# One opening part of 512 tokens instead of two halves, earlier attention dots, centring on TensorE and sums on GpSimd in an eight-core transformer-like block

### What is the reference?

```python
# x (8, 2048, 128), adj (8, 2048, 2048); k = 64; C = 32 blocks
h = layernorm(x); Whc = (h @ W).reshape(B, C, k, F)
e = leaky(Whc @ a, 0.2)
scores = softmax(blocks(adj) * e[..., None, :], -1)
out = scores @ Whc
y = leaky(out @ W1 + b1, 0.01); y = leaky(y @ W2 + b2, 0.01); y = y @ W3 + b3
z = y + out
x = x + (z - mean(z)) / sqrt(var(z) + eps) * ln_g + ln_b

n = layernorm(x); w = softmax(mean(n, axis=0) @ Wr + br)        # per position, 8 experts
h = relu(bn1(einsum('bfd,edh->bfeh', n, W1) + b1))
h = relu(bn2(einsum('bfeh,ehk->bfek', h, W2) + b2))
x = x + einsum('bfed,fe->bfd', einsum('bfeh,ehd->bfed', h, Wo) + bo, w)
```

### What does the change do?

- Group 0 is one part of 512 tokens. The part numbers are then the group numbers, and attention uses three PSUM banks (F0, F1, F2); before, two of its uses borrowed the banks of L2.
- `fdot` of groups 2 and 3 is done at the start, into a corner of the bank Z1, and ScalarE copies the results to SBUF (`dots`); `weigh` of those groups reads that copy.
- The columns of `W3` and the vector `b3` are centred on TensorE (a matmul with `centre`, which is 1/128 minus the identity), as is `W`. With every summand of z centred, `gain` needs no mean: it is one multiplication of 512 elements that reads z as soon as it is there, instead of four instructions of 128 with the mean as a scalar.
- The sums over `e1t` are done as two additions on GpSimd and a shorter reduce on DVE. The low parts of the router's weights take two instructions fewer.
- x of group 0 is loaded ahead of its transposed copy, and batch-norm vectors come with the later weights.
- The lists of stages of all four engines are new.

```diff
-PARTS = ((0, 0, 2), (0, 2, 4), (1, 0, 4), (2, 0, 4), (3, 0, 4))
-X1N_ON_DVE = (0, 1)
+PARTS = ((0, 0, 4), (1, 0, 4), (2, 0, 4), (3, 0, 4))
+X1N_ON_DVE = (0,)
...
-        USES = ((F[0], "a0 c0 r0 a3 c3 r2"), (F[1], "z0 z2 z3 z4"), (F[2], "a1 c1 c2 r1 a4 c4 r3"), (Z2[:, 0, :], "z1 L2.0"),
-                (Z2[:, 1, :], "a2 L2.1"))
+        USES = ((F[0], "a0 c0 r0 a2 c2 r2"), (F[1], "z0 z1 z2 z3"), (F[2], "a1 c1 r1 a3 c3 r3"))
...
+            sp.dma_start(tok_in[0][:, 0:GB * P], tok[0][:, 0:GB * P]).then_inc(s.x0_landed, 16)
             sp.dma_start(xt[0][:, :], xt_in[0]).then_inc(s.xt0_landed, 16)
-            sp.dma_start(tok_in[0][:, 0:GB * P], tok[0][:, 0:GB * P]).then_inc(s.x0_landed, 16)
...
-                    pe.transpose(W_PSUM[:, 0:P], wt_c[:, :], ident[:, :])
+                    pe.matmul(W_PSUM[:, 0:P], wt_c[:, :], centre[:, :], start=True, stop=True)
...
+                if name == "ends":
+                    pe.wait_ge(s.pack_landed, 16)
+                    pe.wait_ge(s.w_ready, 1)
+                    pe.matmul(W3_PSUM, w3t, centre[:, :], start=True, stop=True)
+                    pe.matmul(B3_PSUM, b3, centre[:, :], start=True, stop=True).then_inc(s.ends_done, 1)
...
-                        mm = pe.matmul(bank("a", i)[:, b * P:b * P + 1], xt[g][:, columns(b)], wa_col[:, :], start=True, stop=True)
+                        to = bank("a", i)[:, b * P:b * P + 1] if g < 2 else DOTS_PSUM[:, (g - 2) * GB + b:(g - 2) * GB + b + 1]
+                        mm = pe.matmul(to, xt[g][:, columns(b)], wa_col[:, :], start=True, stop=True)
...
+                if name == "dots":
+                    act.wait_ge(s.fdot_done, len(PARTS))
+                    act.activation(late_dots[:, :], DOTS_PSUM, ACT.Copy).then_inc(s.dots_ready, 1)
...
+                if name == "centre":
+                    dve.tensor_scalar(centre[:, :], ident[:, :], 1.0 / P, None, ALU.subtract).then_inc(s.centre_ready, 1)
...
-                    dve.wait_ge(s.aggr_b_done, i + 1)
-                    for b in range(chunks.start, chunks.stop):
-                        done = dve.scalar_tensor_tensor(gained[g % 2][:, b, :], bank("z", i)[:, columns(b)],
-                                                        mean_var["b"][g][:, b, 0:1], lng, ALU.subtract, ALU.mult)
-                    done.then_inc(s.gained, 1)
+                    dve.wait_ge(s.z_done, i + 1)
+                    dve.tensor_tensor(gained[g % 2][:, chunks, :], by_chunk(bank("z", i))[:, chunks, :],
+                                      lng.unsqueeze(1).broadcast_to([P, n, P]), ALU.mult).then_inc(s.gained, 1)
...
-                    dve.tensor_reduce(sums1[:, :], e1t[:, :, :], AX, ALU.add).then_inc(s.e1_summed, 1)
+                    dve.tensor_reduce(sums1[:, :], e1_pairs[:, :, 0:C // 2], AX, ALU.add).then_inc(s.e1_summed, 1)
...
+                if name == "e1_sum":
+                    pool.tensor_tensor(e1_pairs[:, :, :], e1t[:, :, 0:C], e1t[:, :, C:P], ALU.add).then_inc(s.e1_paired, 1)
+                    pool.tensor_tensor(e1_pairs[:, :, 0:C // 2], e1_pairs[:, :, 0:C // 2], e1_pairs[:, :, C // 2:C], ALU.add
+                                       ).then_inc(s.e1_fours, 1)
...
 PE_ORDER = order("""
-    warm.7 wprep warm.2 fdot.0 fdot.1 warm.6 fdot.2 warm.6 turn.0 warm.4 turn.1 warm.2 mix.0 mix.1 mlp1.0 mlp1.1
-    mlp2.0 zmix.0 mlp2.1 zmlp.0 zmix.1 turn.2 zmlp.1 e1_turn.0 mix.2 warm.2 mlp1.2 mlp2.2 e1_turn.1 zmix.2 warm.2
-    x_turn.0 warm.2 x_turn.1 zmlp.2 warm.2 L1.0 L1.1 router.0 L1.2 L1.3 L2.0 rw_turn.0 L2.1 y_bias.0 route.0 L1.4
...
+    warm.7 wprep warm.3 fdot.0 warm.6 ends warm.6 fdot.1 turn.0 warm.8 mix.0 fdot.2 mlp1.0 zmix.0 mlp2.0 turn.1
+    warm.1 zmlp.0 fdot.3 warm.8 e1_turn.0 warm.1 mix.1 warm.2 e1_turn.1 zmix.1 warm.2 mlp1.1 warm.1 x_turn.0 mlp2.1
+    L1.0 L1.1 router.0 L2.0 zmlp.1 L1.2 route.0 L1.3 rw_turn.0 L2.1 y_bias.0 L2.2 x1_turn.0 L3.0 turn.2 L1.4 L2.3
...
 DVE_ORDER = order("""
...
+    steady centre mask w_centre stats_a.0 weigh.0 bn probs.0 stats_a.1 pt.0 bn2 weigh.1 b3 stats_a.2 probs.1 offset
+    stats_z.0 gain.0 pt.1 x1.0 stats_c.0 e1_lo.0 e1_lo.1 x1n.0 weigh.2 x_lo.0 feat.0 h1_lo.0 logit.0 h1_lo.1 rw.0
+    gain.1 probs.2 h2.0 h1_lo.2 stats_z.1 h2.1 h1_lo.3 pt.2 stats_a.3 x1.1 h1_lo.4 stats_c.1 h1_lo.5 h2.2 shift.1
...
 POOL_ORDER = order("""
...
+    consts rstd_a.0 xb.0 bn_rstd rstd_a.1 rw_zero e1_sum e2_scale.0 e2_scale.1 rstd_b.0 e2_lo.0 rstd_c.0 rstd_a.2
+    e2_lo.1 eo_lo.0 eo_lo.1 h2_lo.0 rstd_b.1 xb.1 rstd_a.3 h2_lo.1 rstd_c.1 h2_lo.2 h2_lo.3 xb.2 h2_lo.4 rstd_b.2
...
```

More of the change, by code:

```diff
@@ L33 @@
 _at = 0
-for _name, _width in (("wt", P), ("w1", P), ("a", 1), ("bn", 5 * 2 * NE), ("w2", P), ("w3", P), ("lng", P), ("lnb", P),
-                      ("b1", 1), ("b2", 1), ("wr", NE), ("br", NE), ("bo", P), ("b3", P)):
+for _name, _width in (("wt", P), ("w1", P), ("a", 1), ("bn", 5 * 2 * NE), ("w2", P), ("lng", P), ("lnb", P), ("b1", 1),
+                      ("b2", 1), ("wr", NE), ("br", NE), ("bo", P), ("w3t", P), ("b3", P)):
     PACK[_name] = slice(_at, _at + _width)
@@ L38 @@
 PACK_WIDTH = _at
-PACK_FIRST = PACK["bn"].stop
-PARTS = ((0, 0, 2), (0, 2, 4), (1, 0, 4), (2, 0, 4), (3, 0, 4))
-X1N_ON_DVE = (0, 1)
+PACK_FIRST = PACK["a"].stop
+PARTS = ((0, 0, 4), (1, 0, 4), (2, 0, 4), (3, 0, 4))
+X1N_ON_DVE = (0,)
 def parts_up_to(g):
@@ L113, in __init__ @@
         self.mlp2_ready = new("mlp2_ready")
+        self.centre_ready = new("centre_ready")
+        self.ends_done = new("ends_done")
+        self.w3_ready = new("w3_ready")
+        self.dots_ready = new("dots_ready")
         self.b3_hi_ready = new("b3_hi_ready")
@@ L152, in __init__ @@
         self.bn_abs_ready = new("bn_abs_ready")
+        self.e1_paired = new("e1_paired")
+        self.e1_fours = new("e1_fours")
         self.e1_summed = new("e1_summed")
@@ L205, in build @@
         packed = sb("packed", [P, PACK_WIDTH])
-        wt, w1, w2, w3, lng, lnb, bo, b3 = (packed[:, PACK[k]] for k in ("wt", "w1", "w2", "w3", "lng", "lnb", "bo", "b3"))
+        wt, w1, w2, w3t, lng, lnb, bo, b3 = (packed[:, PACK[k]] for k in ("wt", "w1", "w2", "w3t", "lng", "lnb", "bo", "b3"))
         a_col, b1_col, b2_col, wr, br = (packed[:, PACK[k]] for k in ("a", "b1", "b2", "wr", "br"))
@@ L209, in build @@
         g_col, v_col, m_col, be_col, c_col = (bn[:, i, :, :] for i in range(5))
+        centre = sb("centre", [P, P])
+        w_ready_sb = sb("w_ready_sb", [P, 2 * P])
+        w_c, ww1 = w_ready_sb[:, 0:P], w_ready_sb[:, P:2 * P]
+        w3_c = sb("w3_c", [P, P])
         b3_hi = sb("b3_hi", [P, P], F32R)
@@ L213, in build @@
         e1_abs = sb("e1_abs", [P, NE, P], BF16)
+        e1_pairs = sb("e1_pairs", [P, NE, C])
         sums1 = sb("sums1", [P, NE])
@@ L235, in build @@
         wa_col = sb("wa_col", [P, 1])
-        w_ready_sb = sb("w_ready_sb", [P, 2 * P])
-        w_c, ww1 = w_ready_sb[:, 0:P], w_ready_sb[:, P:2 * P]
+        late_dots = sb("late_dots", [P, 2 * GB])
         var_col = sb("var_col", [P, 2, NE])
@@ L304, in build @@
         W_PSUM, WA_PSUM, WARM_PSUM = Z1[:, 0, 0:2 * P], Z1[:, 1, 0:1], Y[:, :]
+        W3_PSUM, B3_PSUM = Z1[:, 0, 0:P], Z1[:, 0, P:2 * P]
+        DOTS_PSUM = Z1[:, 1, 8:8 + GB * 2]
         E1_PSUM = [Z1[:, 1 - h, :].rearrange("p (e h) -> p e h", h=P) for h in range(2)]
@@ L318, in wait_free @@
                 engine.wait_ge(s.gained, i + 1)
+                engine.wait_ge(s.stat_b_done, i + 1)
             if kind == "c" and i in LAST:
@@ L384, in stage @@
                         pe.wait_ge(s.wa_ready, 1)
-                    wait_free(pe, f"a{i}")
+                    if g < 2:
+                        wait_free(pe, f"a{i}")
                     if chunks.start == 0:
@@ L396, in stage @@
                     g, chunks, cols, n = spot(i)
+                    if g >= 2:
+                        wait_free(pe, f"a{i}")
                     pe.wait_ge(s.probs_ready, i + 1)
@@ L432, in stage @@
                     g, chunks, cols, n = spot(i)
+                    if i == 0:
+                        pe.wait_ge(s.w3_ready, 1)
                     pe.wait_ge(s.mlp2_ready, i + 1)
                     for b in range(chunks.start, chunks.stop):
-                        mm = pe.matmul(bank("z", i)[:, columns(b)], mlp2[g % 2][:, columns(b)], w3, start=False,
+                        mm = pe.matmul(bank("z", i)[:, columns(b)], mlp2[g % 2][:, columns(b)], w3_c[:, :], start=False,
                                        stop=(b == chunks.stop - 1))
@@ L462, in stage @@
                     wait_free(pe, f"r{g}")
+                    pe.wait_ge(s.rw_split_ready, g + 1)
                     pe.wait_ge(s.rw_ready, g + 1)
@@ L477, in stage @@
                     if i == 0:
-                        pe.wait_ge(s.wa_ready, 1)
+                        pe.wait_ge(s.dots_ready, 1)
                     if i == 1:
-                        pe.wait_ge(s.w_ready, 1)
+                        pe.wait_ge(s.w3_ready, 1)
+                        pe.wait_ge(s.b3_ready, 1)
```

(89 more changed lines are left out.)

28 lines of the change are left out of this document (11 added, 17 removed).

### What does the profiler show before the change?

One profiled execution on the slowest core, in us unless ns is written; L12 is line 12 of the kernel. 1 busy time (PEld: TensorE's weight loads), 2 busy tenths in 40 slices (PEclk: granted clock), 3 DMA queues, 4 the chain that ended last, 5 costly groups with the idle time before them and its releaser, 6 DMA issues. The chain is left out here.

```text
span 127.5 us, 2072 instructions; the slowest of 8 cores (125.0 to 127.5 us)
## 1 busy us (share of the span) xinstructions
PE 117.1 (92%) x561; PEld 78.8 (62%) x563; DVE 102.0 (80%) x328; ACT 93.3 (73%) x219; POOL 75.4 (59%) x77
## 2 busy tenths in 40 slices
PE   5899998969867899999999999999999999999990
PEld 1477465827533486577577777676676666667850
DVE  1388369899899999989999997899996989667602
ACT  4014739961555999978985899986899997999920
POOL 3760610227976285297997904477287295489980
PEclk9999999999999999999999999999999999999999
DMA  3899960000000000000000200000002000002002
GB/s 109 199 320 308 331 231 2 8 0 0 0 0 0 0 0 3 0 5 0 0 3 0 82 5 0 3 3 0 0 0 82 5 0 0 0 0 82 0 0 82
DMA packets 2602, 5.93 MB, mean 47 GB/s; under 512 B 288, under 2 KB 544, under 8 KB 2592
## 3 DMA queue, kind: packets, MB, share of 16 engines
q1 hardware_dynamic: 2592, 5.82, 14.3%
HBM read 4.77 MB, written 1.05 MB: 46 GB/s over the span
## 5 line engine op out<-in xcount | busy, mean ns | idle before, releaser
L934 POOL TENSOR_TENSOR h_lo<-h,h_hi 128x512 fp32r<-128x512 f32 x32 | 41.4, 1311 | 22.7 <-ACT h_hi L646 22.7
L870 DVE TENSOR_TENSOR h<-Z,route 128x512 f32<-128x512 f32 x32 | 21.7, 686 | 4.4 <-ACT Z L640 4.0
L640 ACT ACTIVATE Z<-Z,t_col,s_col 128x512 f32<-128x512 f32 x32 | 23.5, 757 | 1.1 <-PE Z L511 0.9
L861 DVE SCALAR_TENSOR_TENSOR h_lo<-Z,h_hi 128x512 fp32r<-128x512 f32 x32 | 21.4, 683 | 2.3 <-ACT h_hi L634 2.3
L646 ACT ACTIVATE h_hi<-h 128x512 fp32r<-128x512 f32 x32 | 19.8, 636 | 2.3 <-DVE h L870 2.1
L634 ACT ACTIVATE h_hi<-Z 128x512 fp32r<-128x512 f32 x32 | 18.5, 599 | 3.2 <-PE Z L498 3.2
L508 PE MATMUL Z<-h_hi,e_hi 128*128 128x512 f32 x32 | 15.5, 484 | 0.2 <-POOL e_lo L938 0.2
L394 PE MATMUL Y<-steady 128*128 128x512 bf16 x33 | 13.5, 548 | 1.6 <-DVE steady L666 1.5
L519 PE MATMUL Y<-h_hi,eo_hi 128*128 128x512 f32 x32 | 14.1, 440 | 0.0
L522 PE MATMUL Y<-h_lo,eo_hi 128*128 128x512 f32 x32 | 12.8, 400 | 0.2 <-POOL h_lo L934 0.2
L494 PE MATMUL Z<-x_hi,e_hi 128*128 128x512 f16 x32 | 12.3, 383 | 0.5 <-DVE h_lo L861 0.5
(11 more groups left out here) (163 smaller groups left out, 249.5 us busy)
## 6 DMA issues: line engine op xcount, KB each, us to landing
tok_in<-in_tok_dram SPq DMA_DIRECT2D x3, 384.0 KB, 10.1
xt<-in_xt_dram SPq DMA_DIRECT2D x4, 256.0 KB, 7.9
out_dram<-out_sb SPq DMA_DIRECT2D x4, 256.0 KB, 2.0
e1t<-in_e1t_dram SPq DMA_DIRECT2D x1, 512.0 KB, 8.8
e<-in_e_dram SPq DMA_DIRECT2D x1, 512.0 KB, 10.0
eo<-in_eo_dram SPq DMA_DIRECT2D x1, 512.0 KB, 11.1
packed<-in_pack_dram SPq DMA_DIRECT2D x1, 393.0 KB, 5.8
tok_in<-in_tok_dram SPq DMA_DIRECT2D x1, 256.0 KB, 4.8
```

The lines of the kernel that those rows point to most:

```text
L640: act.activation(Z2[:, i % 2, :], Z2[:, i % 2, :], ACT.Relu, bias=t_col[:, 1, e:e + 1], scale=s_col[:, 1, e:e + 1]).then_inc(s.h2_relu_rea ...
L861: dve.scalar_tensor_tensor(h1_lo[d][:, :], Z1[:, i % 2, :], 0.0, h1_hi[d][:, :].bitcast(F32), ALU.max, ALU.subtract).then_inc(s.h1_lo_read ...
L870: dve.tensor_tensor(by_batch(h2[i % Q_DEPTH]), Z2[:, i % 2, :].rearrange("p (b q) -> p b q", q=C), route[g % 2][:, e, :].unsqueeze(1).broa ...
L934: pool.tensor_tensor(h2_lo[i % DEPTH][:, :], h2[i % Q_DEPTH][:, :], h2_hi[i % DEPTH][:, :].bitcast(F32), ALU.subtract).then_inc(s.h2_lo_re ...
```

### What were the times without the change?

| what | before |
|---|---|
| median of 3 runs | 129.75 us (129.46 to 130.0) |
| profiled execution, its own time | 129.23 us |
| its span (slowest core; the cores: 125.0 to 127.5) | 127.5 us |
| PE busy | 117.1 us (92%) |
| DVE busy | 102.0 us (80%) |
| ACT busy | 93.3 us (73%) |
| POOL busy | 75.4 us (59%) |

### What happened to the run time?

Change in run time: -0.75%.

The kernel after the change takes 0.9925 of the time before (95% interval 0.9896 to 0.9954): 129.93 us becomes 129.0 us (129.93 x 0.9925), 1.0 us faster, where 2.4 us were forecast. All ratios here compare undisturbed runs alone, of the changed kernel four of nine: in the other five one core or more had TensorE at its lower clock level for a while, they took 130.9 to 138.7 us, and the median of all nine, 130.9 us, is above that of before.

A forecast was written before the change was run, and what follows sets the result against it. The opening and the 32 expert steps, with TensorE and VectorE both near their limit, were taken to set the time: 129.75 - 1.3 (steps) - 1.0 (opening) = 127.4 us, between 125.2 and 130.2.

The forecast's parts named there:

- the direction: Whole kernel: faster by over 0.5% with chance 0.72, within 0.5% 0.12, slower 0.16.
- the opening: The stretch until the experts flow; the first h was put at about 42.2 us, 1 us sooner than 43.26.
- L2 no longer waits for the low half of e2: Opening: e2 is scaled before the norm's powers, so L2 can start by about 37 us, not 39.09.
- L1 starts sooner too: Opening: the forecast had group 0 reach L1 no sooner than 34.38 us, perhaps at 35 us.
- the steps: The 32 expert steps; about 2 us saved on each of TensorE and VectorE side by side, counted as 1.3 us.
- The saving on TensorE: Expert steps: the dots of groups 2 and 3 taken out of TensorE's work, 2.0 us.
- The stage `gain`: VectorE in the steps: four instructions (1.1 us a group) become one of an estimated 0.69 us, saving 0.4 us a group.
- the three groups counted: Expert steps: the gain saving of 0.4 us on VectorE was counted for each of three groups.
- TensorE and VectorE both limit the steps: Expert steps: TensorE busy throughout, VectorE 18.90 and 17.94 of 20 us; savings on both should mostly shorten them.
- VectorE's savings: Expert steps: 0.4 us for each of three groups from gain, about 0.2 us a group from router weights, together about 2 us.

### Why the forecast had the direction and missed the size

The change made the kernel 1.0 us faster, where 2.4 us were forecast, and the main cause is the clock of TensorE in the opening, which the forecast did not see. In the profiled run before, core 0, the slowest, ran at the lower level (1.2 GHz) until 16 us and ended 2.5 us later than core 5, which rose early and held the upper level (spans of 127.5 and 125.0 us). In the profiled run after, all eight cores rose by about 7.5 us and held, and the slowest took 126.5 us. The kernel before with nothing but nine more warm matmuls in its opening took 0.9834 of its time (interval 0.9781 to 0.9886), more gain than the whole change had (0.9925), and its cores with an undisturbed clock took 125.1 to 125.7 us where the changed kernel's take 125.7 to 126.5. At equal clock the change is therefore 0.5 to 0.9 us slower, not faster: its middle span is 126.05 us against 125.5 with those nine matmuls, and its last output is done at 123.5 us (the middle of the cores) against 122.6 on the two undisturbed cores of before. That the forecast had the direction is luck. The Trainium skill, page "TensorE: Matmul & The Clock Gate", section "The HAM clock gate (the 'warmup' mystery)", says that the half-rate state is the default and that activity lifts it. The traces agree: the upper level was lost after a wait of 1.44 us for data, and with that wait filled by warm matmuls no core lost it.

The 1.0 us are also not safe. Five of nine runs of the changed kernel took 130.9 us or more. Its opening no longer has cores that rise late (none of 56 in its traces and those of its variants, against 9 of 32 with the opening of before), but it has a wait of its own, for VectorE's probs of group 0: of seven cores that waited 1.45 us or more there, five fell to the lower level, and each was the slowest of its run. Filling that wait was not tried.

Point by point, where "the first h" is VectorE's first product of a second-layer result with its router weight, the mark by which the forecast measured the opening:

- The forecast let the opening gain 1.0 us by the first h: low by a factor of 2.4. Between cores with an undisturbed clock the first h came 2.4 us sooner (38.4 in place of 40.8 us); the slowest core showed 5.3, the rest being its late clock. L2 no longer waits for the low half of e2, as forecast; and against the forecast L1 starts sooner too, at 31.1 in place of 31.9 us. That a true delay there counts in full was shown by 3.0 us of warm matmuls ahead of L1, which made the median core 2.95 us longer.
- The forecast let the steps save 2 us, of which 1.3 us remain at the end: this step failed. From the first h to the last output core 1 takes 85.0 us in place of 81.9, 3.1 us more, not 1.3 less. VectorE did not even have less work there: it is busy for 71.1 us of that stretch in place of 69.2, and TensorE for 81.0 in place of 80.7. The saving on TensorE was real: with the dots of groups 2 and 3 put back there the median core took 1.9 us longer. The stage `gain` is one instruction of 0.68 us as forecast, but only two of the three groups counted lie behind the first h. Both savings were eaten by what the forecast had not priced.
- What it had not priced is where the new lists put group 1's norm. Before, GpSimd's power and VectorE's x1 of group 1 ran ahead of the first h (x1 at 39.8 us, h at 41.4, core 1); after, they stand behind it (h at 38.4, x1 at 44.3), since GpSimd's list has the low half of the first h2 ahead of them. L1 of step 8, which needs them, comes 14.6 us behind the first h in place of 9.5. The kernel before with that one move reached its first h 1.0 us sooner behind the start of L1, then took 14.4 us to L1 of step 8, and had its last output 3.8 us later on a core that kept its clock in the steps. The forecast took the first h as the measure of the opening, and it is not: part of the shorter opening was work moved behind the mark. Counted from the start of L1 to the last output the change costs 1.6 us (92.4 us in place of 90.7 on core 1), against the 0.8 us by which L1 starts sooner.
- That TensorE and VectorE both limit the steps, as I read from their busy shares, is half wrong. With 1.4 us of VectorE's work taken out of group 0's steps they stayed 26.5 us long; with 1.0 us of TensorE's waits taken out as well, 26.2 us. Added TensorE work counts there and removed VectorE work does not. A chain across four engines fits this; it was not shortened by itself.
- VectorE's savings were also partly lost to GpSimd. On core 1 those instructions of VectorE that take over 0.05 us more than the median of their kind take 4.0 us too much in all, against 1.3 us before. The largest are probs.2 (the attention weights of group 2) just ahead of the first h, 1.67 us in place of 0.69, and one quarter of x1 of group 2 shortly ahead of h of step 8, 1.38 in place of 0.34; both end just behind a subtraction on GpSimd, by 0.56 and 0.15 us. With probs.2 ahead of that subtraction it took 0.69 us and the median core ended 0.7 us sooner. The Trainium skill, page "SBUF — State Buffer", section "SBUF: two separate sides", says that VectorE with two operands in SBUF and GpSimd reading SBUF take turns at a shared port pair, whole instruction by whole instruction. The trace agrees in these cases, and differs in one: four such quarters of x1 kept their 0.34 us beside a GpSimd power of 1.1 us that reads SBUF too.

Still open: no version was tried with group 1's norm ahead of the first h in all of the new lists. The last stretch, from h of step 24 to the last output, is 18.2 us in place of 16.2, while the 8 steps ahead of it are 1.5 us shorter. The trace shows work behind a mark again: in that stretch TensorE starts L1 of six steps in place of three, nine more matmuls of 512 columns, and L3 of no more than before. The two stretches together are 0.5 us longer, and what that comes from was not tested.

### What carries over to other kernels?

Before a gain is summed, look at every core's first expert matmul, not at the slowest core alone: where they differ by microseconds with the same program, the slowest core's trace is one of a slow clock, and a change can win or lose by that alone. Fill with idle matmuls the waits that are long on any core, not only those of the core shown. Judge an opening by the end and by the first step of the next group, not by the first step of the first; follow for each item that a new list moves behind the mark who waits for it, through every engine's list. Busy shares of 90% on two engines do not say that work taken from either shortens the stretch; put back a microsecond on one at a time and see.

### What did the runs show of the hardware?

- TensorE could be shown as busy without a break and stay at the lower level: in the kernel before with seven more warm matmuls, one core was busy for 4.00 of 4.00 us from 4 to 8 us and 4.70 of 4.70 to 12.7 us, and its warm matmuls started 0.43 us apart until then; six others of the same program were at 0.216 us by 7 us. The rise came at 4 us on the earliest core and at 13 us on the latest of that run, which cost up to 3 us of span (127.8 against 124.7).
- A GpSimd power over 4 elements a partition does not hold VectorE up although it takes 1.0 to 1.1 us. This is VectorE's x1 in the kernel after (core 1), four quarters in the usual time, with GpSimd's power beside it:

```profile
44.25 1.14 DVE L783 SCALAR_TENSOR_TENSOR x<-gained,rstd_b,xb 128x128 f32<-128x128 f32 x4
```

```profile
44.38 1.10 POOL L940 TENSOR_TENSOR rstd_a<-ve_a,neg_half 128x4 f32<-128x4 f32 x1 [1.12 <-DVE ve_a L694]
```

  A subtraction over 512 elements did: it stretched a quarter of x1 from 0.34 to 1.38 us.
